# A two-layer graph attention kernel: the fold of layer 1's weights moves from the first stage to the stage between the layers

## What was changed

The fold leaves `prepare`: its weights are loaded, prepared on Pool and VectorE, multiplied on TensorE and copied by ScalarE in `between`, in room of the tables that is free there. `xT` is loaded by ScalarE's queue in two halves of 64 partitions, and the f1 matmuls alternate between them. The adjacency loads are issued behind the small inputs without a wait. In `between` the third pieces of two heads are written straight into the wide tiles by VectorE, the rest of these copies are shared out anew between Pool and ScalarE, the table and piece copies of VectorE are reordered around the flag, and the first weighted x (`xw_pair`, pair 0) is made by VectorE at the start of layer 1 and no longer by Pool and VectorE in `between`.

```diff
 def prepare
-        xT_sb = g.sb("xT_sb", [F, N], F32, local)
+        xT_sb = g.sb("xT_sb", [P, N // 2], F32, local)
+        def f1_chunk(k):
+            half, c = k % 2, k // 2
+            at = half * (N // 2) + c * BANK
+            return half, slice(c * BANK, (c + 1) * BANK), slice(at, at + BANK)
 sync
-            sp.wait_ge(w_loaded, 16 * len(weights))
             for u in range(RAW):
                 load_adj(sp, g, 0, u)
 scalar
-                for dst, src in weights:
-                    act.dma_start(dst, src).then_inc(w_loaded, 16)
+            for half in range(2):
+                act.dma_start(xT_sb[half * F:(half + 1) * F, :],
+                              g.xT[:, half * (N // 2):(half + 1) * (N // 2)]).then_inc(xT_loaded, 16)
 vector
-            dve.wait_ge(w_loaded, 16 * len(weights))
-            (the fold's preparation: vwT_d, qk_d, vb_bc, pw_sum, pb_sum, pw_sb, pb_sb)
...
-            dve.wait_ge(pe_fold, 1)
-            (copies to g_fold, vp_fold, out_bias)
 tensor
+            for half in range(2):
+                nc.tensor.matmul(ps[0][half * F:(half + 1) * F, 0:P], w0T_sb[:], a_wide[:, 0, :], start=True, stop=True)
...
-                nc.tensor.matmul(ps[1 + n % F1_BANKS], wa1[:], xT_sb[:, n * BANK:(n + 1) * BANK], start=True,
+                half, cols, _ = f1_chunk(n)
+                rows = slice(half * F, (half + 1) * F)
+                nc.tensor.matmul(ps[1 + n % F1_BANKS], wa1[rows, :], xT_sb[rows, cols], start=True,
                                  stop=True).then_inc(pe_f1, 1)
...
-            (the fold's matmuls)

 def between
 gpsimd
+            pool.wait_ge(w_loaded, 16 * len(weights))
+            (qk_d, vwT_d and vb_bc made by tensor_tensor and tensor_copy on Pool, each fold_in + 1)
...
+            pool.wait_ge(fold_copied, 5)
             nc.gpsimd.tensor_tensor(g.x1[:], g.x1[:], over_rows(g.out_bias[:], [P, NT, F]),
...
-            for piece in range(1, PIECES):
-                (copies of the later pieces into wide_j)
-            nc.gpsimd.tensor_tensor(g.xw_pair[:, 0, :, 0, :], x1_one, over_columns(g.w_f[:, :, 0], [P, NT, F]),
-                                    ALU.mult).then_inc(x1_full, 1)
 sync
+            for dst, src in outer:
+                sp.dma_start(dst, src).then_inc(pw_centred, 16)
+            for dst, src in weights[4:]:
+                    sp.dma_start(dst, src).then_inc(w_loaded, 16)
 vector
-            (w_last set and copied, eps set)
+            dve.wait_ge(pw_centred, 32)
+            (pw_sum, pb_sum, pw_sb, pb_sb)
...
-                step_of(nc.vector.tensor_copy(pieces[:, :, :, 2, heads], part))
+            for product in range(2):
+                for side, wide in ((0, wide_i), (1, wide_j)):
+                    row = product * PRODUCTS + (5, 2)[side]
+                    nc.vector.tensor_copy(wide[:, :, :, row], value[:, :, 2 * product + side, 0:2]
+                                          ).then_inc(wide_ready, 1)
...
             step(nc.vector.tensor_reduce(reach[:, 0:1], flat, AX.X, ALU.max))
+            take_table(2)
+            take_table(3)
             step(nc.vector.tensor_reduce(reach[:, 1:2], flat, AX.X, ALU.min))
...
+            take_table(5)
+            take_pieces(0)
             dve.wait_ge(flag_turned, 1)
             (flag set)
+            take_pieces(2)
 scalar
+            for dst, src in weights[:4]:
+                    act.dma_start(dst, src).then_inc(w_loaded, 16)
...
+                    act.wait_ge(folded_all, 1)
+                    (copies to vp_fold, out_bias, w_last, in half 1 ahead of centered)
+                    act.wait_ge(qk_folded, 1)
+                    (copies to g_fold, in half 0 between the squares and the root)
...
+            for product in range(2):
+                spread(copy, wide_i, product, 2 * product, 1, slice(3, 5, 1), 2)
+                last = spread(copy, wide_j, product, 2 * product + 1, 1, slice(1, 5, 3), 2)
 tensor
                 last.then_inc(num_made, 1)
+            pe.wait_ge(fold_in, 6)
+            (the fold's matmuls into ps[7] and ps[6], with a wait for pw_centred between)
             pe.wait_ge(ones_set, 1)
...
-            pe.wait_ge(wide_ready, 2)
+            pe.wait_ge(wide_ready, 6)

 def layer1
 vector merged
+                for e in range(2):
+                    nc.vector.tensor_tensor(xw_pair[:, 0, :, e, :], x1_one, over_columns(g.w_f[:, :, e], [P, NT, F]),
+                                            ALU.mult).then_inc(xw_ready, 1)
 tensor merged
-                        if jt == 0 and q >= 1:
-                            pe.wait_ge(xw_ready, q)
+                        if jt == 0:
+                            pe.wait_ge(xw_ready, 2 + q)
```

More of the change, by code:

```diff
@@ L253, in prepare @@
     w0_loaded = sem("w0_loaded")
[L254 removed]
+    consts = sem("consts_ready")
     dve_step = sem("prep_dve_step")
@@ L280, in prepare @@
         w_0 = g.sb("w_0", [P, NT], F32, local)
[L281 to L294, removed]
+        x_copy = g.x1_one[:, 0:N // 4].bitcast(BF16)
+        x_total = g.sb("x_total", [P, 1], F32, local)
+        xsum = g.sb("xsum", [P, P], F32, local)
         ps = [local.enter_context(nc.psum_tensor(f"prep_ps{i}", [P, BANK], F32))[:] for i in range(8)]
@@ L340, in _ @@
         def _(act):
-            with nc.allow_non_contiguous_dma(reason="biases of one column"):
-                for dst, src in weights:
-                    act.dma_start(dst, src).then_inc(w_loaded, 16)
-            act.wait_ge(xT_loaded, 16)
+            for half in range(2):
+                act.dma_start(xT_sb[half * F:(half + 1) * F, :],
+                              g.xT[:, half * (N // 2):(half + 1) * (N // 2)]).then_inc(xT_loaded, 16)
+            act.wait_ge(xT_loaded, 32)
             nc.scalar.activation(x_copy, xT_sb[:], ACT.Copy, accum_out=x_total[:]).then_inc(xsum_made, 1)
@@ L398, in _ @@
                 dve.wait_ge(pe_f1, n + 1)
-                nc.vector.tensor_scalar(r0_bc[:, n * BANK:(n + 1) * BANK], ps[1 + n % F1_BANKS], beta[:],
+                nc.vector.tensor_scalar(r0_bc[:, f1_chunk(n)[2]], ps[1 + n % F1_BANKS], beta[:],
                                         LIMIT / (1.0 - SLOPE0), ALU.add, ALU.min).then_inc(f1_taken, 1)
@@ L406, in _ @@
             dve.wait_ge(xsum_made, 1)
-            nc.vector.tensor_scalar(xsum[:], g.ones[0:F, :], x_total[:], None, ALU.mult).then_inc(xsum_spread, 1)
+            nc.vector.tensor_scalar(xsum[:], g.ones[:], x_total[:], None, ALU.mult).then_inc(xsum_spread, 1)
             dve.wait_ge(pe_hsum, 1)
             step(nc.vector.tensor_copy(g.hsum[:], ps[6][:, 0:F]))
-            dve.wait_ge(pe_fold, 1)
[L412 to L418, removed]
         @block.tensor
@@ L444, in _ @@
                 f1_row(n)
[L446 to L460, removed]
             pe.wait_ge(w0_loaded, 32)
             pe.wait_ge(xsum_spread, 1)
-            nc.tensor.matmul(ps[6][:, 0:F], xsum[:], g.w0_twice[0:F, :], start=True, stop=True).then_inc(pe_hsum, 1)
+            nc.tensor.matmul(ps[6][:, 0:F], xsum[:], g.w0_twice[:], start=True, stop=True).then_inc(pe_hsum, 1)
 def layer0(nc, g):
@@ L742, in between @@
     xT_last = sem("x1T_last")
+    w_loaded, fold_in, pw_centred = sem("weights_loaded"), sem("fold_in"), sem("pw_centred")
+    qk_folded, folded_all, fold_copied = sem("qk_folded"), sem("folded_all"), sem("fold_copied")
+    NP = H // 2
+    VP_AT = 2 * TYPES * H
+    BIAS_AT = VP_AT + NP * F
     SCORE_BANKS = (5, 6, 0, 1)
@@ L757, in between @@
         _, rt, jt, ct, _ = TABLES_AT
+        room = [g.tables[:, at:at + 512] for at in range(jt, jt + 10 * 512, 512)]
+        qk_d = g.tables[:, jt:jt + 1024].rearrange("p (d c) -> p d c", c=P)
+        vb_bc = g.tables[0:F, jt + 1024:jt + 2048].rearrange("p (h c) -> p h c", h=H)
+        qk, qk_bias = room[4].rearrange("p (d c) -> p d c", c=F), room[9][:, 0:2 * DC].unsqueeze(2)
+        a_sb = room[5].rearrange("p (d c) -> p d c", c=TYPES * H)
+        vwT_sb, vwT_d, pw_sb = (room[n][0:F, :].rearrange("p (h c) -> p h c", h=H) for n in (6, 7, 8))
+        vb_sb, pw_sum = room[9][0:F, 8:8 + H], room[9][0:F, 16:16 + H]
+        pb_sb, pb_sum = room[9][0:1, 32:32 + F], room[9][0:1, 24:25]
+        outer = ((pw_sb, g.pw.rearrange("(h d) c -> d h c", d=F)), (pb_sb, g.pb.rearrange("(o c) -> o c", o=1)))
+        weights = ((qk[:, 0:DC, :], g.qwT.rearrange("(d p) c -> p d c", p=P)),
+                   (qk[:, DC:2 * DC, :], g.kwT.rearrange("(d p) c -> p d c", p=P)),
+                   (qk_bias[:, 0:DC, :], g.qb.rearrange("(d p o) -> p d o", p=P, o=1)),
+                   (qk_bias[:, DC:2 * DC, :], g.kb.rearrange("(d p o) -> p d o", p=P, o=1)),
+                   (a_sb, g.a_cat.rearrange("(d p) c -> p d c", p=P)),
+                   (vwT_sb, g.vwT.rearrange("(h d) c -> d h c", d=F)),
+                   (vb_sb, g.vb.rearrange("(h d) -> d h", d=F)))
         s12_all = g.tables[:, jt:jt + 2 * NT * KH]
@@ L837, in _ @@
             pool.memset(wide_j[:], 0.0).then_inc(ones_set, 1)
```

(134 more changed lines are left out.)

39 lines of the change are left out of this document (9 added, 30 removed).

## What the kernel has to compute

```python
# layer 0 (N = 4096, 64 features)
h = x @ W
f1, f2 = h @ a1, h @ a2
e = leaky_relu(f1[:, None] + f2[None, :], 0.01)
e = where(adj > 0, e, -1e12)
x = layernorm(x + elu(softmax(e, axis=1) @ h))
# layer 1 (8 heads, D = 512, 8 kinds)
Q, K, V = x @ Qw + Qb, x @ Kw + Kb, x @ Vw + Vb
S1 = einsum('id,kdh->ikh', Q, A1)
S2 = einsum('jd,kdh->jkh', K, A2)
kidx = clip(adj, 0, 7)
e = S1[rows[:, None], kidx] + S2[rows[None, :], kidx]
e = where(adj >= 0, leaky_relu(e, 0.2), 0.0)
out = einsum('ijh,jhd->ihd', softmax(e, axis=1), V.reshape(n, h, d)).reshape(n, h * d)
x = layernorm(x + out @ Pw + Pb)
```

## Baseline

| what | before |
|---|---|
| median time (lowest to highest of 3) | 1878.82 us (1877.1 to 1880.77) |
| profiled execution: its own time, its span | 1879.92 us, 1878.1 us |
| TensorE busy, VectorE busy | 95%, 89% of the span |
| VectorE's first clip of layer 0 starts | 46.52 us |
| the stage between the layers starts (off_max) | 313.06 us |
| the flag `general` is set | 382.06 us |
| last instruction of that stage (VectorE's copies of the pieces) ends | 383.52 us |
| layer 1's first matmul | 388.41 us |
| DMA in 20 to 40 us | 392 and 387 GB/s |

### Its profile

One profiled execution on the slowest core, in us unless ns is written; L12 is line 12 of the kernel. 1 busy time (PEld: TensorE's weight loads), 2 busy tenths in 40 slices (PEclk: granted clock), 3 DMA queues, 4 the chain that ended last, 5 costly groups with the idle time before them and its releaser, 6 DMA issues. The chain is left out here.

```text
span 1878.1 us, 28209 instructions
## 1 busy us (share of the span) xinstructions
PE 1789.7 (95%) x10749; PEld 545.0 (29%) x10749; DVE 1669.8 (89%) x1337; ACT 1378.6 (73%) x1443; POOL 1387.3 (74%) x1204
## 2 busy tenths in 40 slices
PE   5899999479999999999999999999999999999997
PEld 3334335422222222222222222222222222222222
DVE  4899997769999999999999999999999999999995
ACT  2899995457777777777777777777777777777774
POOL 0778774357787878787878787878878787878782
PEclk9999999579999999999999999999999999999999
DMA  8899981032343121213121312122222212221111
GB/s 241 296 333 334 325 284 64 20 67 68 81 85 71 59 70 59 69 57 71 58 76 53 80 51 77 51 77 61 67 61 66 71 58 71 59 69 60 46 57 23
DMA packets 176401, 185.32 MB, mean 99 GB/s; under 512 B 24602, under 2 KB 141146, under 8 KB 175864
## 3 DMA queue, kind: packets, MB, share of 16 engines
q1 hardware_dynamic: 154118, 165.94, 30.3%
q10 hardware_dynamic: 22146, 17.57, 2.9%
HBM read 163.69 MB, written 19.78 MB: 98 GB/s over the span
## 5 line engine op out<-in xcount | busy, mean ns | idle before, releaser
L1603 DVE COPY_PREDICATED t_tile<-tables,l_ps 128x1024 f32<-128x1024 int8 x1024 | 1340.7, 1310 | 122.0 <-PE l_ps L1658 15.1
L1458 POOL TENSOR_SCALAR t_tile<-tables,tau_f 128x1024 f32<-128x1024 f32 x1024 | 1128.5, 1114 | 303.8 <-PE l_ps L1672 292.7
L1534 ACT ACTIVATE l_ps<-l_ps 128x1024 f32<-128x1024 f32 x1024 | 1032.4, 1008 | 365.9 <-PE l_ps L1648 343.3
L1672 PE MATMUL l_ps<-t_tile,front 128*64 128x512 f32 x4096 | 1108.4, 620 | 0.0
L1648 PE MATMUL l_ps<-tables 12*128 12x512 bf16 x2048 | 399.0, 387 | 7.1 <-issue 6.0
L1658 PE MATMUL l_ps<-tables 6*128 6x512 bf16 x2048 | 398.4, 386 | 4.2 <-ACT l_ps L1534 3.4
L1648 PEld LDWEIGHTS l_ps<-tables 12*128 12x128 bf16 x2048 | 96.6, 91 | 839.1 <-issue 612.3
L1672 PEld LDWEIGHTS l_ps<-t_tile,front 128*64 128x64 f32 x4096 | 203.2, 135 | 234.2 <-issue 232.5
L510 POOL TENSOR_SCALAR t<-r_bc,tau 128x1024 f32<-128x1024 f32 x128 | 197.6, 1560 | 65.8 <-PE u_ps L661 58.2
L536 DVE SCALAR_TENSOR_TENSOR t<-tp,t 128x1024 f32<-128x1024 bf16 x128 | 149.2, 1217 | 20.5 <-ACT x_one L563 19.2
L563 ACT ACTIVATE x_one<-tp 128x2048 int8<-128x2048 bf16 x64 | 119.5, 1872 | 28.9 <-PE tp L635 28.9
(11 more groups left out here) (190 smaller groups left out, 375.5 us busy)
## 6 DMA issues: line engine op xcount, KB each, us to landing
tables<-in_adj SPq DMA_DIRECT2D x32, 2048.0 KB, 10.4
tables<-codes_t SPq DMA_DIRECT2D x512, 128.0 KB, 2.3
codes_t<-x_one ACTq DMA_DIRECT2D x64, 256.0 KB, 7.2
tables<-r_rows SPq DMA_DIRECT2D x32, 512.0 KB, 10.6
front<-rec_rows SPq DMA_DIRECT2D x30, 256.0 KB, 4.1
tables<-j_rows SPq DMA_DIRECT2D x4, 288.0 KB
xT_sb<-in_xT SPq DMA_DIRECT2D x1, 1024.0 KB, 15.4
out_nodes<-o SPq DMA_DIRECT2D x4, 256.0 KB, 2.6
```

What stands on the lines that cost most here:

```text
L1458: nc.gpsimd.tensor_scalar(t_tile[:, n % T_TILES, e, :], r0_rows[:, v % 2, e, :], NEVER, g.tau_f[:, jt, h:h + 1], ALU.min, ALU.max).then_in ...
L1534: nc.scalar.activation(half, half, ACT.Relu, scale=-1.0).then_inc(rectified, 1)
L1603: nc.vector.copy_predicated(t_tile[:, n % T_TILES, e, :], code_tile[:, n % CODE_TILES, :], slot[s % SLOTS1].rearrange("p c k -> p (c k)")) ...
L1672: last = nc.tensor.matmul(acc[e * F:(e + 1) * F, c, :], xw_pair[:, q % 2, jt, e, :], t_tile[:, n % T_TILES, e, c * BANK:(c + 1) * BANK], s ...
```

## Measured

New time over old: 0.9916, so faster.

| | before | after |
|---|---|---|
| median time (lowest to highest) | 1879.4 us (1877.1 to 1880.77, 4 runs) | 1864.24 us (1861.9 to 1864.82, 4 runs) |
| ratio, 95% interval | | 0.9916 [0.9904, 0.9928] |
| profiled execution: time, span | 1879.92, 1878.1 us | 1861.9, 1860.1 us |

The kernel is 15.2 us faster. The execution that was profiled after the change is the fastest of its four; its span is 18.0 us shorter.

What follows compares the result with a forecast made beforehand. Two stretches where engines wait in a chain were priced: the first 46.5 us and the stage between the layers. 1878.8 - 17.5 - 4.5 = 1856.8, less 1 (clock), plus 1.5 (f1 pairs); predicted 1857 us, range 1850 to 1865.

Steps and rivals of the forecast that it cites:

- VectorE waits for the weights, folds to 23.1, and only then comes beta: First stage: the fold after the last weight holds up beta; without it beta comes at 17.6 us.
- Each pair of f1 matmuls overlaps, and VectorE sets the pace, 6 us: First stage: xT's halves lie on different partitions, so paired matmuls overlap and VectorE's 8 x 0.75 us run to 23.7.
- x lands at 11.2: First stage without the fold: x lands at 11.2 us, VectorE's passes end at 15.8, layer 0's first clip comes at 29.
- The fold costs nothing between the layers: Stage between: the fold goes to Pool, ScalarE and a TensorE idle from 328 to 336, so it is charged nothing.
- The flag comes 4.5 us sooner: Stage between: shared copies end about 2.4 us sooner, VectorE's last cut loses its Pool product; flag some 4.5 us sooner.
- The product goes to VectorE's start of layer 1, where it idles: The product that ran beside VectorE's last cut (3.92 against 0.7 us) moves to layer 1's start, where VectorE idles.
- A busier TensorE may keep its clock for the scores: Stage between: TensorE, busy later, may keep its clock for the scores, up to 3 us more, counted at a third.
- allowances for clock and pairs: In the sum: less 1 us for the clock, plus 1.5 for f1 pairs that may not overlap.

## Review

### Why the prediction was right in its direction and too large by 7 us

Measured: 1864.24 us against 1879.4, 15.2 us faster. Forecast: 1857, a gain of 22, range 1850 to 1865. The direction holds and the time lies at the upper edge of the range.

**The main cause.** The first stage is 15.1 us shorter: layer 0's first clip comes at 31.41 and not at 46.52 us, and layer 0 takes 266.5 us in both. Two further kernels split this. With the fold and its loads left out of the kernel before (and the adjacency requested early), the clip came at 38.66 (7.86 us, and a time of 1871.11 us). With the two halves of xT as well, still loaded behind x, it came at 30.21 (8.45 us more, 1863.95 us). Moving xT's load to ScalarE's queue then lost 1.2 us, of which some 0.4 is within what this stage varies by. So the halves were worth about as much as the removal of the fold, taken in this order; the halves with the fold kept were not run.

**"VectorE waits for the weights, folds to 23.1, and only then comes beta": this step failed.** Without any fold beta came at 22.23 and not at 24.01 us; I had 17.6. TensorE's transpose of the maximum stands in its queue behind two f1 matmuls, and these wait for xT, which landed at 18.7 us before and at 17.0 without the fold's loads. In the trace before:

```profile
18.80 3.75 PE L431 MATMUL prep_ps<-xT_sb,wa 64*128 64x512 f32 x4 [12.81 <-DMA xT_sb<-in_xT]
```

The transpose follows at 22.48 and ends at 22.85; VectorE's fold ends at 23.1. Two waits ended within half a microsecond of each other, and the profile named one. In the changed kernel beta came at 19.43 because xT had landed by then, loaded in halves and first; the forecast gave that no credit. That its beta is 1.8 us off (19.43 against 17.6) and not 4.6 (22.23 against 17.6) is luck in this step. (Its small pass starts at 15.83 and ends at 16.02, not 15.8; the 1.8 us to beta hold from its start, 17.65 to 19.43 in the trace after.) What the fold did cost is the end of the stage: its matmuls (34.4 to 43.1 us) and copies, 6.1 us. The forecast held this saving without naming it: it had 5.3 us from the last take of f1 to the clip, 5.16 were measured, and 11.2 stood before.

**"Each pair of f1 matmuls overlaps, and VectorE sets the pace, 6 us": right.** The six matmuls behind beta took 5.69 us and not 10.61, the eight takes ran from 19.77 to 26.25, 6.5 us (6.1 in three other kernels with the same first stage). With the matmuls ordered half by half the clip came 2.4 us later, with one overlapping pair still left. This agrees with the Trainium skill, TensorEngine Tiling (Array Packing), section Key Properties: different tiles of the array, here two of 64 rows, can load weights and multiply in parallel.

**"x lands at 11.2": mis-sized by 1.8 us.** It landed at 13.0, since xT, requested ahead of it on another queue, took its share first (8.6 us). With xT behind it, x landed at 10.65. This and 0.7 us between beta and the last take (6.8 and not 6.1), less 0.1 behind it, put the clip at 31.4 and not at 29: 2.4 of the 7 us.

**"The fold costs nothing between the layers": this failed, by 2.7 us.** An engine that idles said nothing about VectorE, which does wait. Half, 1.3 us, is VectorE's stand for the projection weights until 303.08 us, half is two passes of 1.79 and 1.98 us beside Pool's fold work, where 1.23 is their length alone. With the fold left out there the first cut came 2.66 us sooner in the stage. The Trainium skill, SBUF — State Buffer, section Who interferes with whom, says that a VectorE instruction with two SBUF inputs contends with a GpSimd instruction that reads SBUF, and that casts can contend as well. The two passes bear that out: both read two operands from SBUF, while a pass with one operand in PSUM took 1.22 us beside the same work. So does a cast of 64 columns, which took 4.17 us beside a Pool product (354.14 to 357.92) and 0.71 without one.

**"The flag comes 4.5 us sooner": right in kind, 5.4 measured** (12.44 us of lead at the first cut, 17.83 at the flag). The table transposes waited 3.72 us and not 6.07, and the last cut took 0.56 and not 3.92. From the first cut to the last copy the gain is 6.0 us.

**"The product goes to VectorE's start of layer 1, where it idles": this failed, by 2.7 us.** The idle time of 7.35 us ahead of the first select stood like this in the trace before:

```profile
388.41 0.61 PE L1648 MATMUL l_ps<-tables 12*128 12x512 bf16 x4 [5.97 <-issue]
...
390.88 5.08 DVE L1603 COPY_PREDICATED t_tile<-tables,l_ps 128x1024 f32<-128x1024 int8 x4 [7.35 <-POOL t_tile L1458]
```

After the change VectorE's first instruction of the new block, whose operands were ready, came at 371.97, 0.7 us behind TensorE's first matmul. By this most of the 7.35 us was the change of block, in which VectorE ran nothing, and only the 2.5 us from the first matmul to the first select were room. The product's 4.5 us put the first select 5.2 us behind that matmul. The move is still a gain: with the products back between the layers the kernel took 1866.25 us, and layer 1's first matmul came 4.9 us later.

**The change of block, not in my sum: 1.2 us lost.** From the last copy to the first matmul it was 4.9 us before and 6.1 after. With no row load in flight it was 5.8, with the fold left out 8.1, and with only the order of the f1 matmuls changed 6.9, although that edit lies some 340 us ahead. In this stretch the engines also read the flag and pass a branch. What sets it is open.

**"A busier TensorE may keep its clock for the scores": it did not.** TensorE was busy to 317.1, idle to 324.1, and the scores ran at 0.50, which is 1.2 GHz, as before.

Together: 15.1 - 2.7 + 6.0 (flag and last copy) - 1.2 - 2.7 = 14.5 us at the first select. Against the 21.5 us that the forecast adds up to, this is 2.4 (first stage) + 2.7 (fold) + 1.2 (change of block) + 2.7 (product) less 1.5 (last copy) less 0.5 (allowances for clock and pairs) = 7.0 us too little. The profiled span gained 3.5 us more than that mark, since TensorE's clock came back to 1.00 at about 383.4 us, 7 us behind the first select, where it had taken 15 (about 405.9). The stretches before (length, busy time and count of PE, PEld, DVE, ACT and POOL, granted clock, DMA share, GB/s):

```profile
404.00:406.00 2.00, 2.00 (x8) 0.29 (x4) 1.31 (x1) 1.01 (x1) 2.00 (x2) 0.52 0.00 0
406.00:408.00 2.00, 2.00 (x16) 0.59 (x16) 1.30 (x1) 1.15 (x2) 0.51 (x2) 1.00 0.52 98
```

Steps there took 2.45 us at 0.50 and 1.41 at 1.00, so an estimate from these is that 8.1 us less of the slow clock give 8.1 x (1 - 1.41 / 2.45) = 3.4. This is not a sure gain: in the other kernels with the changed stage between the layers the clock came back 9.4 to 12.5 us behind the first select, and the median of the changed kernel shows 15.2 us and not 18.0. Why it came back sooner is open.

### What to carry to other kernels

Before you take a piece of work off an engine, look for the second wait that ends just behind the one the profile names, in other engines' queues too: here it left 1.8 of the 6.4 us expected at beta. Matmuls with a contraction of 64 that only one half of the partitions feeds were worth splitting over both halves, for their load as well. Idle time ahead of an engine's first instruction in a new block is no room for work placed in that block, and work put on Pool is free only while VectorE doesn't read two operands from SBUF or cast beside it.

### What was not expected of the hardware

- The two f1 matmuls on different halves took 2.08 us as a pair and 3.75 on the same half.
- Behind x on the same queue, xT to 64 partitions in one DMA landed 5.7 us after x (ScalarE starts on it at 17.00, VectorE on x at 11.26), and in two DMAs to one half of the partitions each 4.4 us after (15.06 and 10.65): 183 against 238 GB/s for 1.05 MB, if the time is counted from x's landing. The Trainium skill, SBUF — State Buffer, section "Can I just issue two DMAs to hit both halves?", says that two such DMAs run one after the other and gives +6%; here it was +30%, with rows of 8 and not 16 KB as well, and the measurement decides.
- The f1 matmuls came 0.86 us apart per pass of 512 columns in a stretch whose granted clock reads 1.00, while layer 1's f32 matmuls of 512 columns, two side by side, take 1.08 us for four passes at 1.00 and 1.97 at 0.50. The fold's own matmuls show it with the same shapes and counts: the sixteen of 128x64 took 3.67 us in the first stage (34.44 us, before) and 1.95 in the stage between (312.28 us, after), and both stretches read 1.00. So the clock of the first stage is not to be read from that row.
- The time from the last copy of the stage between to TensorE's first matmul in layer 1 was 4.9 and 5.1 us in the two kernels with the old stage between, and 5.6, 5.8, 6.1, 6.3, 6.9 and 8.1 in the six with the new one. Those of 6.1, 6.3 and 6.9 us have that stage in common, instruction for instruction.
- The early request of the adjacency was not tried by itself, and it came with the removal of the fold in the kernel without it; in no trace here did the first clip wait for it.
